# Layer 3 of a four-layer routed network: moving the small copies of chunks two to four from VectorE to ScalarE

## The chip, the cores and the metric

The kernel runs on one NeuronCore of a Trainium2 chip. Five engines work on their own instruction queues and meet through semaphores: TensorE (matrix products; PE in the rows, its weight loads PEld), VectorE (DVE), ScalarE (ACT), GpSimd (POOL) and SyncE (SP), which issues the DMAs. The metric is the device time of one execution in microseconds; the figure of a kernel is the median of its runs. The rows below come from one profiled execution.

## The reference, cut to what matters

The input `x` is 8 sequences of 128 positions with 128 features. Four layers each add something to `x`. The change is inside the last one, which is a tanh recurrence followed by a mixture of experts with three routers:

```python
# recurrence over the 128 positions, 8 sequences side by side
next_h = tanh(x_t @ Wx + b + prev_h @ Wh)
# mixture on h (1024 rows of 128 features), 12 experts, top 3 of each router
x_addr = h @ P_w.T                                    # 64 address features
dw1, dw2, dw3 = [route(x_addr @ U.T) for U in (U1, U2, U3)]   # softmax over the top 3, zero elsewhere
hid = gelu(sum_e dw1[:, e] * (h @ W1[e].T))           # 512 hidden features
y   = sum_e dw2[:, e] * (hid @ W2[e].T) + dw3 @ b2
x   = x + y
```

## The kernel before, in words

The 128 positions are cut into four chunks of 32 positions, so a chunk is 256 tokens (two tiles of 128). Layer 3's mixture is done chunk by chunk by a function `l3` that every engine has under the same name; the text calls `l3(0)` to `l3(3)` the first to fourth pass. While a pass computes the mixture of its own chunk, it also prepares the routing of the next chunk (where `route_next` is true, the first three passes), and in the first two passes TensorE and ScalarE also carry 32 steps of the recurrence, one small product and one tanh per step, woven between the large products. A row of the trace leaves out digits in names: `l3_in` is `l_in` there, `x3_c` is `x_c`, `hid3` is `hid`.

One pass on TensorE is written out in order:
- 48 groups of three products (hidden layer, output `U`, 24 groups for each half of the hidden features), with a recurrence step after every third group. After group 8 stands the address product of the next chunk (`l3_address`: `M <- l_in, l_pT`), after group 14 its score products (`l3_scores`: `M <- addr, l_uT`).
- four products that put the bias mixture and the residual `x3_c` into the bank `M[0]` (the sums).
- six groups of twelve products (output layer, output `Y`, two tiles by three groups of four experts), with recurrence steps between. The two `Y` banks alternate, so group j waits until VectorE has taken group j-2 (`y_free`).

VectorE in a pass, in order: `mix2` (the second router's weights), `l3_gather` (the next chunk's recurrent state, copied from `h3` into `l3_in` with tokens reordered from position-major to sequence-major), `l3_address` (the address out of `M[0]` into `addr`), `l3_scores`, the ranking and the softmax, which end in `turned`; then the sums out of `M[0]` into `acc_a`, `l3_residual` (the next chunk's residual from `x3` into `x3_c`, reordered in the same way), `l3_weights` (`dwT_third`), and then six rounds j, each of four adds of a `Y` bank into `acc_a` and one `l3_scale` (two experts' weights times `l3_in`, into `gated`).

ScalarE in a pass, in order: 16 recurrence tanhs, with the routing's tanh and the Gelu and rounding of the first hidden half after the eighth and those of the second half after the sixteenth; then the other 16 tanhs with the six `scaled_high` (the rounded part of each `l3_scale` result, `scaled_hi`). GpSimd subtracts to get the remainders `scaled_lo` and `hid_lo`. TensorE needs the pair j of `scaled` before the groups 2j+1 and 2j+2 of the next pass.

SyncE waits for `turned`, stores the first router's weights to DRAM in four DMAs (`dw <- turned`), waits for them, loads them back spread over all partitions (`l_bc <- dw`), and sends `acc_a` out.

`m_free` and `m_full` count the uses of the two `M` banks in one sequence, `l3_ready` counts gather and residual alternately, `rnn_h` counts recurrence steps.

Of the kernel before, what the change touches and what calls it, by code (L numbers as in the profile page):

```python
# [8 lines left out]
ACT = mybir.ActivationFunctionType  # L9
# [3 lines left out]
B, T, D = 8, 128, 128  # L13
CT = 32
CHUNKS = T // CT
N = CT * B
TILES = N // P
# [6 lines left out]
DA = 64  # L24
# [108 lines left out]
M_PRO, M_L3 = 2, 3  # L133
# [9 lines left out]
M0_L3 = M_PRO + len(X)  # L143
# [7 lines left out]
def at(start, n):  # L151

    return slice(start, start + n)
# [19 lines left out]
def adaln_ffn_program(nc, a, out):  # L173
    with ExitStack() as ctx:
        def sb(name, shape, dtype=F32, scope=ctx):
            return scope.enter_context(nc.sbuf_tensor(name, shape, dtype))
# [4 lines left out]
        def psum(name):  # L181
            return ctx.enter_context(nc.psum_tensor(name, [P, 512], F32))

        def sem(name):
            return ctx.enter_context(nc.semaphore(name))
# [32 lines left out]
        h3 = sb("h3", [P, B + T * B])  # L218
        xT = h3[:, B:]
        x3 = sb("x3", [P, T * B])  # L220
# [8 lines left out]
        acc_a = sb("acc_a", [P, TILES, D])  # L229
# [69 lines left out]
        l3_in, x3_c, addr = sb("l3_in", [P, N])[:, :], sb("x3_c", [P, N])[:, :], sb("addr", [DA, N])[:, :]  # L299
# [39 lines left out]
        M = [psum("M0"), psum("M1")]  # L339
# [12 lines left out]
        m_full, m_free = sem("m_full"), sem("m_free")  # L352
# [18 lines left out]
        rnn_pre, rnn_h = sem("rnn_pre"), sem("rnn_h")  # L371
        l3_consts, l3_ready, out_done = sem("l3_consts"), sem("l3_ready"), sem("out_done")
# [215 lines left out]
        def _(sc):  # L588
# [78 lines left out]
            def softmax_tanh(count, n, r=R12):  # L667
                sc.wait_ge(soft_gap, count)
                nc.scalar.activation(r[1][:, 0:n], r[5][:, 0:n], ACT.Tanh, scale=0.5).then_inc(soft_tanh, 1)
# [98 lines left out]
            def scaled_high(c, j):  # L768
                sc.wait_ge(weighted_full, c * (E3 // 2) + j + 1)
                nc.scalar.activation(scaled[0][:, 2 * j:2 * j + 2, :].rearrange("p e n -> p (e n)"), weighted[:, j % 2, :],  # L770
                                     ACT.Copy).then_inc(scaled_hi, 1)


            def l3(c, step, route_next):
                for half in range(2):
                    for s in range(8):
                        step(half * 8 + s)
                    if half == 0 and route_next:
                        softmax_tanh(2 * CHUNKS + c + 2, TILES * NR3 * E3, R3)
                    sc.wait_ge(u_full, U0_L3 + c * 2 + half + 1)  # L780
                    sc.wait_ge(y_full, Y0_L3 + c * Y_L3)
                    nc.scalar.activation(gated[:, half, :], U[half][:, :], ACT.Gelu).then_inc(l3_hid, 1)
                    sc.wait_ge(l3_hid, 2 * c + half + 1)
                    nc.scalar.activation(hid3[0][:, half, :], gated[:, half, :], ACT.Copy).then_inc(l3_hid_hi, 1)
                n = 0
                for j in range(E3 // 2 + 1):
                    for q in range(4 if j < E3 // 2 else 0):
                        n += 1
                        if n % 3 != 0:
                            step(16 + n - n // 3 - 1)  # L790
                    if route_next and j:
                        scaled_high(c + 1, j - 1)
# [8 lines left out]
        def _(dve):  # L801
            own = OwnOrder(dve, dve_own)
            v = nc.vector
# [9 lines left out]
            def stt(out, in0, scalar, in1, op0, op1):  # L813
                return v.scalar_tensor_tensor(out=out, in0=in0, scalar=scalar, in1=in1, op0=op0, op1=op1)  # L814
# [7 lines left out]
            def by_tile(bank):  # L822
                return bank[:, 0:TILES * D].rearrange("p (i d) -> p i d", i=TILES)
# [34 lines left out]
            def softmax_terms(count, g, n, r=R12):  # L858

                m = g * n  # L860
                score, sig_a, sig_b, rank, mask, gap, top, den = r
                dve.wait_ge(soft_tanh, count)
                own(ts(sig_b[:, 0:m], sig_a[:, 0:m], -1.0, ALU.mult, 1.0, ALU.add))
                own(v.reciprocal(sig_b[:, 0:m], sig_b[:, 0:m]))
                own(stt(sig_a[:, 0:m], sig_a[:, 0:m], 1.0, sig_b[:, 0:m], ALU.add, ALU.mult))
# [216 lines left out]
            def w2_low(e):  # L1082
                dve.wait_ge(w2_hi, e + 1)
                tt(l3_dn[1][:, e, :, :], l3_dn_turned[:, e, :, :], l3_dn[0][:, e, :, :], ALU.subtract).then_inc(w2_split, 1)
# [97 lines left out]
            def l3_gather(c):  # L1182

                dve.wait_ge(rnn_h, (c + 1) * CT)
                v.tensor_copy(l3_in.rearrange("p (b t) -> p b t", b=B),
                              h3[:, at(c * N + B, N)].rearrange("p (t b) -> p b t", b=B)).then_inc(l3_ready, 1)

            def l3_residual(c):
                v.tensor_copy(x3_c.rearrange("p (b t) -> p b t", b=B),
                              x3[:, at(c * N, N)].rearrange("p (t b) -> p b t", b=B)).then_inc(l3_ready, 1)  # L1190

            def l3_address(idx, bank):
                dve.wait_ge(m_full, idx + 1)
                v.tensor_copy(addr, bank[0:DA, 0:N]).then_inc(m_free, 1)
# [3 lines left out]
            def l3_scores(idx, bank):  # L1198
                dve.wait_ge(m_full, idx + 1)
                v.tensor_copy(R3[0][:, :], bank[:, 0:GR * E3]).then_inc(m_free, 1)  # L1200
                dve.wait_ge(m_free, idx + 1)
                softmax_gaps(GR, E3, R3)

            def l3_compare(parts=range(3)):
                rank_compare(R3[0], GR, E3, (l3_cmp_a, l3_cmp_b), parts)

            def l3_mask(parts=range(2)):
                rank_mask_top(GR, E3, 3, (l3_cmp_a, l3_cmp_b), R3, parts)

            def l3_weights(c):  # L1210
                dve.wait_ge(comb_ready, 2 * CHUNKS + c + (c > 0))
                turn_weights(third, third_turned, dwT_third).then_inc(third_ready, 1)
# [126 lines left out]
            def l3(c, route_next):  # L1339
                m0, y0 = M0_L3 + c * M_L3, Y0_L3 + c * Y_L3  # L1340
                own(v.tensor_copy(mix2[:, :, :], comb[:, :].rearrange("p (i r e) -> p i r e", i=TILES, r=NR3)[:, :, 1, :]))
                if route_next:
                    l3_gather(c + 1)
                    l3_address(m0, M[0])
                    l3_scores(m0 + 1, M[1])
                    l3_compare()
                    l3_mask()
                    softmax_terms(2 * CHUNKS + 2 + c, GR, E3, R3)
                    softmax_combine(GR, E3, comb, R3)
                for e in range(W2_LATE, E3 if c == 0 else 0):  # L1350
                    w2_low(e)
                sums = m0 + 2 if route_next else m0
                dve.wait_ge(m_full, sums + 1)
                if c:
                    dve.wait_ge(out_done, c * (B * 16))
                v.tensor_copy(acc_a[:, :, :], by_tile(M[0])).then_inc(m_free, 1)
                dve.wait_ge(m_free, sums + 1)
                if route_next:
                    l3_residual(c + 1)
                    l3_weights(c + 1)  # L1360
                for i in range(TILES):
                    for g in range(E3 // 4):
                        j = i * (E3 // 4) + g
                        dve.wait_ge(y_full, y0 + j + 1)
                        for e4 in range(4):
                            e = 4 * g + e4
                            ins = stt(acc_a[:, i, :], Y[j % 2][:, e4 * D:(e4 + 1) * D], mix2[:, i, e:e + 1], acc_a[:, i, :],
                                      ALU.mult, ALU.add)
                            if e4 < 3:
                                own(ins)  # L1370
                            else:
                                ins.then_inc(y_free, 1)
                                dve.wait_ge(y_free, y0 + j + 1)
                        if route_next:
                            l3_scale(c + 1, j)
# [6 lines left out]
        def _(pe):  # L1382
            def mm(out, lhsT, rhs, start=True, stop=True, shared=False):
                return nc.tensor.matmul(out, lhsT, rhs, start=start, stop=stop, skip_group_check=shared)  # L1384
# [10 lines left out]
            def wait_m(idx):  # L1395
                pe.wait_ge(m_free, idx - 1)
# [251 lines left out]

            def l3_address(c, idx, bank):
                pe.wait_ge(l3_ready, 2 * c + 1)  # L1650
                wait_m(idx)
                mm(bank[0:DA, 0:N], l3_pT[:, :], l3_in).then_inc(m_full, 1)

            def l3_scores(addr_idx, idx, bank):
# [140 lines left out]
```

## Time and profile before

| what | value |
|---|---|
| time, median of 3 runs | 628.16 us (627.53 to 628.94) |
| time of the profiled execution | 626.46 us |
| its span, first to last instruction | 624.7 us |
| TensorE busy | 600.5 us, 96% of the span |
| VectorE busy | 348.1 us, 56% |
| ScalarE busy | 286.8 us, 46% |
| GpSimd busy | 110.7 us, 18% |
| granted TensorE clock | 0.996 |

The profiled execution's time is 1.8 us above its span: what lies before the first and after the last instruction. The four passes of layer 3 stand at about 457 to 501, 501 to 545, 545 to 589 and 589 to 625 us of the span.

### The profile page before, as it was taken

Reading aid. Unit: us, or ns where it says so; the run is one execution under the profiler, and the core shown is the slowest. Engines: PE = TensorE matmul, PEld = TensorE weight load, DVE = VectorE, ACT = ScalarE, POOL = GpSimd, SP = SyncE. Lnnn points to the kernel's source line nnn. Section 1 sums busy time; section 2 is a strip of 40 time slices with the busy share of each in tenths; the row PEclk is TensorE's granted clock in tenths of the full one; section 3 lists DMA queues with packets and bytes.
Section 4 is the critical chain, followed back from the end, with each engine's and each line's share of the span. In section 5 each row is a group of like instructions: output and inputs, shape, how many; then the busy total and the mean of one; then the engine's idle time right before and its main releaser. Section 6 shows DMA issues by size and latency. Waiting matters only on the chain.

```text
span 624.7 us, 12422 instructions
## 1 busy us (share of the span) xinstructions
PE 600.5 (96%) x4526; PEld 560.9 (90%) x4526; DVE 348.1 (56%) x1221; ACT 286.8 (46%) x955; POOL 110.7 (18%) x328
## 2 busy tenths in 40 slices
PE   8899999999999999999999999998999999998996
PEld 7688788889999999999999999998989899897895
DVE  4874656755464454455554562158847764765514
ACT  3275645646655456454554556646813332311110
POOL 3044111111111111111111110000301311312310
PEclk8999999999999999999999999999999999999999
DMA  8998000000000000000000000191102002002000
GB/s 254 371 279 136 1 1 2 2 2 1 2 2 1 2 1 2 2 2 1 2 1 2 2 1 3 38 166 49 56 1 102 7 5 103 5 5 103 9 1 8
DMA packets 47477, 26.98 MB, mean 43 GB/s; under 512 B 28424, under 2 KB 42680, under 8 KB 46904
## 3 DMA queue, kind: packets, MB, share of 16 engines
q1 hardware_dynamic: 45392, 25.71, 15.4%
q10 hardware_dynamic: 2024, 0.48, 0.4%
q8 instruction: 36, 0.59, 0.4%
q14 instruction: 25, 0.20, 0.1%
HBM read 25.61 MB, written 0.57 MB: 42 GB/s over the span
## 4 chain that ended last, share of the span: by engine, by line
PE 78%; DVE 13%; ACT 3%; issue 2%; DMA 1%; SPq 0%; POOL 0%; DVEq 0%; POOLq 0%
PE Y L1384 31%; PE U L1384 28%; PE HH L1384 8%; PE ZR L1384 7%; PE M L1384 5%; DVE acc_a L814 3%; DVE gated L806 1%; DMA l_bc<-dw 1%; ACT gated L648 1%; DVE rank L846 1%; DVE acc_b L814 1%; DVE rh L814 1%; DVE cmp_a L806 0%; DMA dw<-turned 0%; DVE fresh L814 0%
## 5 line engine op out<-in xcount | busy, mean ns | idle before, releaser
L1384 PE MATMUL Y<-l_dn,gated 128*128 128x128 f32 x1152 | 162.8, 284 | 1.6 <-DVE acc_a L814 0.9
L1384 PEld LDWEIGHTS Y<-l_dn,gated 128*128 128x128 f32 x1152 | 141.2, 192 | 3.0 <-issue 1.7
L648 ACT ACTIVATE gated<-U,b1T 128x256 f32<-128x256 f32 x256 | 106.6, 473 | 0.0
L1384 PE MATMUL U<-l_x_hi,l_up_hi 128*128 128x256 f32 x256 | 82.8, 323 | 1.0 <-DVE l_x_lo L806 1.0
L630 ACT ACTIVATE h<-ZR,rnn_b 128x8 f32<-128x8 f32 x128 | 34.2, 267 | 92.0 <-PE ZR L1384 89.7
L814 DVE SCALAR_TENSOR_TENSOR fresh<-zr_s,cand 128x8 f32<-128x8 f32 x128 | 21.4, 167 | 94.6 <-ACT cand L626 92.2
L1384 PE MATMUL U<-l_x_hi,l_up_lo 128*128 128x256 f32 x256 | 72.0, 281 | 0.0
L1384 PE MATMUL U<-l_x_lo,l_up_hi 128*128 128x256 f32 x256 | 72.0, 281 | 0.0
L550 POOL TENSOR_SCALAR zh<-zr_s 128x8 f32<-128x8 f32 x128 | 25.7, 201 | 251.7 <-ACT zr_s L622 251.7
L626 ACT ACTIVATE cand<-HH 128x8 f32<-128x8 f32 x128 | 22.7, 177 | 96.3 <-PE HH L1384 96.3
L1384 PE MATMUL U<-scaled_hi,l_up_hi 128*128 128x256 f32 x192 | 58.0, 302 | 1.4 <-POOL scaled_lo L566 1.4
L1384 PE MATMUL U<-scaled_hi,l_up_lo 128*128 128x256 f32 x192 | 54.3, 283 | 0.0
L1384 PE MATMUL U<-scaled_lo,l_up_hi 128*128 128x256 f32 x192 | 54.2, 282 | 0.0
L1384 PEld LDWEIGHTS HH<-rh,gru_u 128*128 128x128 f32 x256 | 39.1, 189 | 13.5 <-DVE rh L814 12.4
L1384 PEld LDWEIGHTS U<-l_x_hi,l_up_hi 128*128 128x128 f32 x256 | 48.7, 190 | 1.5 <-DVE l_x_lo L806 1.1
L1384 PEld LDWEIGHTS U<-l_x_hi,l_up_lo 128*128 128x128 f32 x256 | 48.7, 190 | 0.0
L1384 PEld LDWEIGHTS U<-l_x_lo,l_up_hi 128*128 128x128 f32 x256 | 48.3, 189 | 0.0
L1384 PEld LDWEIGHTS ZR<-h,rnn_w 128*128 128x128 f32 x256 | 41.0, 190 | 7.5 <-ACT h L630 5.1
L1384 PE MATMUL ZR<-h_gru,gru_u 128*128 128x8 f32 x256 | 47.1, 256 | 0.0
L1384 PE MATMUL HH<-rh,gru_u 128*128 128x8 f32 x256 | 40.4, 230 | 5.2 <-DVE rh L814 4.3
L814 DVE SCALAR_TENSOR_TENSOR acc_a<-Y,mix,acc_a 128x128 f32<-128x128 f32 x96 | 33.6, 350 | 20.4 <-PE Y L1384 17.7
L1384 PEld LDWEIGHTS HH<-h_gru,gru_u 128*128 128x128 f32 x256 | 39.5, 191 | 4.6 <-DVE h_gru L814 3.6
(263 smaller groups left out, 1202.0 us busy)
## 6 DMA issues: line engine op xcount, KB each, us to landing
l_bc<-dw SPq DMA_DIRECT2D x4, 1536.0 KB, 6.3
stage<-L_ffn_W_dram SPq DMA_DIRECT2D x4, 768.0 KB, 10.6
w_raw<-L_ffn_W_dram SPq DMA_DIRECT2D x12, 256.0 KB, 6.8
l_up_raw<-L_ffn_W_dram SPq DMA_DIRECT2D x1, 2048.0 KB, 9.4
l_up_raw<-L_ffn_w_dram SPq DMA_DIRECT2D x1, 2048.0 KB, 14.9
l0f_up<-L_ffn_w_dram SPq DMA_DIRECT2D x1, 768.0 KB, 7.0
l0f_dn<-L_ffn_w_dram SPq DMA_DIRECT2D x1, 768.0 KB, 8.6
x<-x_dram SPq DMA_DIRECT2D x1, 512.0 KB, 4.0
```

Source lines behind the costliest of these rows:

```text
L550: own(nc.gpsimd.tensor_scalar(zh[:, :], zr_s[:, 0, :], -0.5, 0.5, ALU.mult, ALU.add))
L626: nc.scalar.activation(cand[:, :], HH[:, at(N + step % CT * B, B)], ACT.Tanh).then_inc(gru_cand, 1)
L630: nc.scalar.activation(h3[:, at((step + 1) * B, B)], ZR[:, at(step % CT * B, B)], ACT.Tanh, bias=rnn_b[:, 0:1]).then_inc(rnn_h, 1)
L648: last = nc.scalar.activation(gated[:, n % 4, h * N:(h + 1) * N], U[n % 2][:, h * N:(h + 1) * N], ACT.Gelu, bias=b1T[:, col:col + 1])
L806: return v.tensor_tensor(out=out, in0=in0, in1=in1, op=op)
L814: return v.scalar_tensor_tensor(out=out, in0=in0, scalar=scalar, in1=in1, op0=op0, op1=op1)
L846: own(v.tensor_reduce(out=grp(rank, g, n), in_=ca, axis=AX.X, op=ALU.add))
L1384: return nc.tensor.matmul(out, lhsT, rhs, start=start, stop=stop, skip_group_check=shared)
```

## The change

Four kinds of VectorE copies go to ScalarE: the three gathers of the next chunk's state, the three address copies, the four copies of the sums, and the three residual copies. The first chunk's gather, address copy and residual copy, which belong to the layer before, stay on VectorE. In ScalarE's queue the gather stands first in a pass, ahead of the first recurrence tanh; the address copy stands behind the third tanh; sums and residual stand behind the second hidden half's rounding and ahead of the seventeenth tanh. VectorE now waits on `m_free` for ScalarE's copy of the sums before it goes on to `l3_weights`. On TensorE the address product waits for one more free bank count, so that all earlier uses of both banks are done.

```diff
             def l3(c, step, route_next):                       # ScalarE
+                m0 = M0_L3 + c * M_L3
+                sums = m0 + 2 if route_next else m0
+                if route_next:
+                    sc.wait_ge(rnn_h, (c + 2) * CT)
+                    nc.scalar.activation(l3_in.rearrange("p (b t) -> p b t", b=B),
+                                         h3[:, at((c + 1) * N + B, N)].rearrange("p (t b) -> p b t", b=B),
+                                         ACT.Copy).then_inc(l3_ready, 1)
                 for half in range(2):
                     for s in range(8):
                         step(half * 8 + s)
+                        if route_next and (half, s) == (0, 2):
+                            sc.wait_ge(m_full, m0 + 1)
+                            nc.scalar.activation(addr, M[0][0:DA, 0:N], ACT.Copy).then_inc(m_free, 1)
...
                     nc.scalar.activation(hid3[0][:, half, :], gated[:, half, :], ACT.Copy).then_inc(l3_hid_hi, 1)
+                sc.wait_ge(m_full, sums + 1)
+                if route_next:
+                    sc.wait_ge(m_free, m0 + 2)
+                if c:
+                    sc.wait_ge(out_done, c * (B * 16))
+                nc.scalar.activation(acc_a[:, :, :], M[0][:, 0:TILES * D].rearrange("p (i d) -> p i d", i=TILES),
+                                     ACT.Copy).then_inc(m_free, 1)
+                if route_next:
+                    nc.scalar.activation(x3_c.rearrange("p (b t) -> p b t", b=B),
+                                         x3[:, at((c + 1) * N, N)].rearrange("p (t b) -> p b t", b=B),
+                                         ACT.Copy).then_inc(l3_ready, 1)
...
                 if route_next:                                  # VectorE
-                    l3_gather(c + 1)
-                    l3_address(m0, M[0])
                     l3_scores(m0 + 1, M[1])
...
-                dve.wait_ge(m_full, sums + 1)
-                if c:
-                    dve.wait_ge(out_done, c * (B * 16))
-                v.tensor_copy(acc_a[:, :, :], by_tile(M[0])).then_inc(m_free, 1)
                 dve.wait_ge(m_free, sums + 1)
                 if route_next:
-                    l3_residual(c + 1)
                     l3_weights(c + 1)
...
             def l3_address(c, idx, bank):                       # TensorE
                 pe.wait_ge(l3_ready, 2 * c + 1)
-                wait_m(idx)
+                if c:
+                    pe.wait_ge(m_free, idx)
+                else:
+                    wait_m(idx)
                 mm(bank[0:DA, 0:N], l3_pT[:, :], l3_in).then_inc(m_full, 1)
```

## Rows read from the trace of the kernel before

**Rows 1.** The page's busy time of each engine, share of span, instructions.

```profile
PE 600.5 (96%) x4526; PEld 560.9 (90%) x4526; DVE 348.1 (56%) x1221; ACT 286.8 (46%) x955; POOL 110.7 (18%) x328
```

**Rows 2.** Chain that ended last, start of the second pass: start us, us, what.

```profile
502.30 0.70 DVE gated L806
...
503.65 0.16 ACT h L630
...
503.86 0.39 PE ZR L1384 x2
...
505.06 0.58 PE M L1384 x2
...
508.43 0.56 PE M L1384 x4
```

**Rows 3.** ScalarE in order of time, second pass: start us, us, instruction [idle before].

```profile
503.02 0.63 ACT L770 ACTIVATE scaled_hi<-gated 128x512 fp32r<-128x512 f32 x1 [2.05 <-DVE gated L806]
503.56 0.25 ACT L630 ACTIVATE h<-ZR,rnn_b 128x8 f32<-128x8 f32 x1
...
524.80 0.63 ACT L784 ACTIVATE hid_hi<-gated 128x512 fp32r<-128x512 f32 x1
526.07 0.27 ACT L630 ACTIVATE h<-ZR,rnn_b 128x8 f32<-128x8 f32 x1 [0.63 <-PE ZR L1384]
```

**Rows 4.** All instruction groups by shape, ScalarE: busy us, mean ns.

```profile
L770 ACT ACTIVATE scaled_hi<-gated 128x512 fp32r<-128x512 f32 x18 | 11.3, 626 | 21.9 <-DVE gated L806 21.9
...
L782 ACT ACTIVATE gated<-U 128x512 f32<-128x512 f32 x8 | 4.7, 593 | 24.2 <-PE U L1384 24.2
...
L682 ACT ACTIVATE l_in<-M 128x256 f32<-128x256 f32 x4 | 1.5, 383 | 1.3 <-PE M L1384 1.3
```

**Rows 5.** The tile l_in: duration ns min/median/max, first and last start, shapes.

```profile
L1152 DVE CAST l_x_hi<-l_in x4: 294/294/294, 178.2 to 415.5; 128x256 fp32r<-128x256 f32 x4
...
L1185 DVE COPY l_in<-h x4: 403/409/427, 404.1 to 547.8; 128x256 f32<-128x256 f32 x4
```

**Rows 6.** Who waited for whom, third pass: us in total, times, longest.

```profile
PE Y L1384 <- DVE acc_a L814: 1.7, 1, 1.7
...
PE U L1384 <- POOL scaled_lo L566: 1.4, 1, 1.4
...
PEld M L1384 <- DVE l_in L1185: 0.2, 1, 0.2
```

**Rows 7.** All engines in order of time, start of the third pass.

```profile
547.72 0.63 ACT L770 ACTIVATE scaled_hi<-gated 128x512 fp32r<-128x512 f32 x1 [2.05 <-DVE gated L806]
...
548.27 0.65 PE L1384 MATMUL M<-l_in,l_pT 128*64 128x256 f32 x2
...
548.42 1.28 POOL L566 TENSOR_TENSOR scaled_lo<-gated,scaled_hi 128x512 fp32r<-128x512 f32 x1 [1.38 <-ACT scaled_hi L770]
...
549.42 0.28 PE L1384 MATMUL U<-scaled_hi,l_up_lo 128*128 128x256 f32 x1
...
549.54 0.28 PE L1384 MATMUL U<-scaled_lo,l_up_hi 128*128 128x256 f32 x1
549.76 0.38 PE L1384 MATMUL U<-scaled_hi,l_up_hi 128*128 128x256 f32 x1
```

**Rows 8.** VectorE in order of time, third pass.

```profile
547.80 0.41 DVE L1185 COPY l_in<-h 128x256 f32<-128x256 f32 x1
...
565.36 0.42 DVE L1356 COPY acc_a<-M 128x256 f32<-128x256 f32 x1 [4.11 <-PE M L1384]
565.82 1.54 DVE L1189 COPY x_c<-x 128x256 f32<-128x256 f32 x1
...
568.11 1.51 DVE L814 SCALAR_TENSOR_TENSOR acc_a<-Y,mix,acc_a 128x128 f32<-128x128 f32 x4
573.05 0.69 DVE L806 TENSOR_TENSOR gated<-l_bc,l_in 128x512 f32<-128x512 f32 x1 [3.43 <-DMA l_bc<-dw]
```

**Rows 9.** Waits of SyncE's queue, the three passes: us, times, longest.

```profile
SPq L474 <- DMA dw<-turned: 4.1, 3, 2.1
```

## What the change should do to the time, worked out before it was run

> **What bounds the kernel now.** I read the page first: TensorE is busy 96% of the span, VectorE and ScalarE about half [rows 1]. So an edit outside TensorE counts only where TensorE waits, or where a chain through other engines ends in such a wait. Next I followed the chain of waits through layer 3. In the first two passes it stays on TensorE, but at the start of the second pass it leaves it: the last `l_scale` result of VectorE (from 502.30), its rounding on ScalarE, the first recurrence tanh behind it, and then the second recurrence step on TensorE at 503.86 [rows 2]. The same moment in ScalarE's own order shows the two instructions back to back: rounding at 503.02, tanh at 503.56 [rows 3]. There ScalarE's queue is what TensorE waits for.
>
> Then I read the waits of the third pass, the only one with routing work but without recurrence products to cover it. TensorE waits there 0.2 us for `l_in`, 1.7 us for a free `Y` bank and 1.4 us for GpSimd's remainder [rows 6]. The last two come from one chain: scores, ranking, store and reload of the weights, and then VectorE's rounds, the first of which sits 3.43 us idle for the reload [rows 8]. The reader should see that in this pass everything from the address product on is one chain, so a delay of the gather reaches the end undiminished, while VectorE's work between the ranking and the reload is free.
>
> **The gather, moved.** VectorE copies it in 0.409 us (median) [rows 5]. No row shows ScalarE doing it. The nearest are its 128x512 copy, 0.626 us, and its 128x512 and 128x256 Gelu from a bank, 0.593 and 0.383 us [rows 4]; taking the difference of the last two, 0.21, off the first gives 0.41 us for 256 elements. That is the value I use. Ends: 0.25, the 8-element tanh [rows 3], and 0.63, as if it cost as much as 512 elements [rows 4]; the farthest row is the 1.54 us of VectorE's own residual copy in the third pass [rows 8], which I keep out of the likeliest case because all 18 of ScalarE's rounding copies average 0.626 [rows 4].
>
> So duration hardly changes; the place in the queue does. VectorE did the gather behind its last `l_scale` while ScalarE rounded that result. Now it stands behind the rounding, on ScalarE.
>
> - First pass: ScalarE has no work between its last early rounding and the first tanh. Cost nothing; if that idle time were gone, it would be one gather ahead of a tanh, as in the next line.
> - Second pass: rounding at 503.02, gather at 503.56 where the tanh was, and the tanh follows. Two adjacent instructions overlap by 0.63 - 0.54 = 0.09 us [rows 3], so the tanh moves by 0.41 - 0.09 = 0.32 us, and so does the recurrence step for which TensorE already waits. TensorE is the chain from there on: +0.32 us.
> - Third pass: rounding starts at 547.72, so the gather starts at about 548.26 and ends at 548.67; VectorE's ended at 547.80 + 0.41 = 548.21, and the address product began 0.06 later, at 548.27 [rows 7, 8]. It moves to 548.73, +0.46 us. Two groups later TensorE now waits for GpSimd, whose remainder ends at 549.70: that product starts 0.22 after its predecessor, where the one before stands 0.12 behind its own [rows 7]. These 0.10 us vanish when TensorE comes later. Net +0.36 us, on the chain that I just called undiminished.
>
> With 0.25 instead of 0.41 the two terms are 0.16 and 0.20, with 0.63 they are 0.54 and 0.58, with 1.54 they are 1.45 and 1.49.
>
> A row and a rule about the step of this copy: the gather reads every eighth float; VectorE's copy with that step takes 0.409 us, its rounding of as many adjacent elements 0.294 [rows 5], a ratio of 1.39. At the same ratio ScalarE's gather takes 0.57 us and the terms are 0.48 and 0.52. The Trainium skill, SBUF — State Buffer, section "Door 1: The DMA port swizzle", says that memory lines are 16 bytes and that each access which moves to another line pays a penalty; a step of 32 bytes does so at every element. It gives no size; an estimate that lets the penalty double the 0.41 makes the gather 0.82 us and the sum 1.50.
>
> **The address copy.** 2.79 us lie between the end of the address product at 505.64 and the start of the score products at 508.43 [rows 2]. The third tanh (0.27 us, as in rows 3) and a copy of at most 0.63 fit. Queued behind its wait is the fourth tanh, whose step TensorE issues after the address product anyway. Cost nothing; without this cover, at most one copy a pass.
>
> **Sums and residual.** In the second pass ScalarE idles 0.63 us before the seventeenth tanh [rows 3]. Two copies of 0.41 with overlap, started at 524.80 + 0.54 = 525.34, end their claim on the queue at 525.98, before the tanh's 526.07. With a residual of 0.63 the tanh would be 0.13 late, twice over both passes, if nothing covers it. In the third and fourth pass no tanh stands behind them. The waits added there (sums, score bank, the outputs of the pass before) are met by then or by the very product that VectorE waited for; on VectorE `l3_weights` and the first add stand behind the new wait, and in the third pass 3.43 us of idle time follow [rows 8]. TensorE's stricter bank wait concerns copies of a pass earlier. Cost nothing. No DMA is moved.
>
> **VectorE's time.** In the third pass 0.42 + 1.54 us of copies go away before the first add at 568.11 [rows 8]. Worth nothing, because the round behind that add still waits for the reload.
>
> **Sum.** 0.32 + 0.36 = +0.68 us: 627.14 us on the scale of the profiled execution (626.46, its span and the 1.8 us around it), which lies 1.7 us under the median of the runs. On the scale of the median, 628.16 + 0.68 = 628.8 us. What a measurement of this kernel can tell from no change is about 0.2%, 1.26 us.
>
> **The rivals.**
>
> *Hidden.* The gather costs ScalarE less than 0.25 us more queue time, or TensorE makes the delays good elsewhere. For it: the terms are small, and TensorE's starts follow modelled ends. Against: both places show a wait already [rows 2, 6]. Time: 628.2 us.
>
> *Slow strided read, slower than before.* Place: the gather at the two boundaries. Price: the gather's time less 0.09 in the second pass and less 0.05 in the third, as the two terms above are made, so the sum is twice the gather's time minus 0.14. It decides from a gather of 0.70 us on, where the sum passes 1.26 us. At 0.63 the sum is 1.12 us, 629.3; at 1.54 it is 2.94 us, 631.1. For it: a step costs VectorE 39% [rows 5]. Against: that is far from the 70% that it takes. The skill's rule on lines, above, belongs to this case; it has no size that settles it.
>
> *Freed VectorE, faster.* If the first add and its successors in the third pass waited for the two copies, 1.96 us would come off and 626.9 us would be left. Against: the reload ends the wait, 3.43 us after VectorE is ready [rows 8]; it decides only if the reload lands that much earlier. For it: the residual copy's 1.54 us against 0.41 for the like gather [rows 8]. The Trainium skill, SBUF — State Buffer, section "Who interferes with whom", says that a VectorE copy and a GpSimd instruction can lock each other out while ScalarE waits for no one; the 1.54 us agree.
>
> *A shorter store.* SyncE's three waits for its own store are 4.1 us in total, the longest 2.1 [rows 9], so the others average 1.0. If the long one, in the third pass's chain, is chance, 1.1 us come off: 628.8 - 1.1 = 627.7 us.
>
> **How the numbers follow.** Forecast (+0.4 to +1.1) 0.58, hidden 0.15, slow read 0.14, shorter store 0.07, freed VectorE 0.06. Of the slow read about 0.09 lie over the bound of 1.26 us, and of the forecast's upper end with the scatter of the runs another 0.06: slower 0.15. Faster: the freed VectorE's 0.06 and a little of the short store, 0.07. The rest, 0.78, is within 0.2%. Range: below to 627.4, the shorter store with some scatter, leaving the freed VectorE out; above to 630.2, a gather of about 1.1 us (sum 2.06), leaving the farthest row out.
>
> **What would show it.** Right: a gather of about 0.41 us on ScalarE directly behind the rounding in both passes, the second recurrence step of the second pass 0.3 us later against the product before it, TensorE's wait for `l_in` in the third pass at about 0.66 us instead of 0.20, the waits of 1.7 and 1.4 us unchanged. Wrong: a gather over 0.7 us; a seventeenth tanh that TensorE waits for; a store or reload in the third pass that differs by more than 1 us; or VectorE's first round in the third pass no longer waiting for the reload.

## The result, and the profile after

| | before | after |
|---|---|---|
| median of all 20 runs, us | 627.55 | 629.58 |
| ratio after to before, 95% interval | | 1.0030 (1.0017 to 1.0044) |
| profiled execution, us | 626.46 | 631.07 |
| its span, us | 624.7 | 629.3 |
| its mean granted clock | 0.996 | 0.989 |

Ratios here and below leave out the runs in which the whole program ran at a clock of about 0.96. The change costs 0.30%, 1.9 us with an interval of 1.1 to 2.8. The median lies inside the range 627.4 to 630.2, 0.8 us above the forecast of 628.8. The cost is past the 0.2% (1.26 us) that the prediction took as no change, though its interval reaches below that.

The two profiled executions are 4.6 us apart, more than the medians are, so they can't be subtracted as wholes. Layer 3 begins 4.55 us later in the one of after, behind code that the change doesn't touch; the last section shows where the time went. I therefore measure inside layer 3, from the start of the first pass's address product to the start of the third pass's score copy. The chain that ended last gives both ends: start us, us, what. Before:

```profile
460.38 0.58 PE M L1384 x2
...
552.05 0.24 DVE score L1200
```

After, with what stands at the start of the second and third pass:

```profile
464.93 0.58 PE M L1398 x2
...
506.85 0.70 DVE gated L827
507.58 0.63 ACT scaled_hi L770
508.21 0.56 ACT l_in L779
508.77 0.16 ACT h L630
508.97 0.39 PE ZR L1398 x2
...
510.17 0.58 PE M L1398 x2
...
552.13 0.69 DVE gated L827
552.85 0.63 ACT scaled_hi L770
553.48 0.57 ACT l_in L779
554.09 0.65 PE M L1398 x2
...
557.75 0.24 DVE score L1221
```

The gather, which wasn't on the chain in [rows 2], now stands on it twice, between the rounding and the tanh and between the rounding and the address product. From the first pass's address product to the third pass's score copy it was 91.67 us and is 92.82 us: +1.15. Half of it comes at the second pass: its address product, at 505.06 in [rows 2], came 44.68 us after the first pass's and now comes 45.24 after it, +0.56.

ScalarE in order of time, the places of [rows 3], and the sums behind them:

```profile
507.58 0.63 ACT L770 ACTIVATE scaled_hi<-gated 128x512 fp32r<-128x512 f32 x1 [2.05 <-DVE gated L827]
508.11 0.65 ACT L779 ACTIVATE l_in<-h 128x256 f32<-128x256 f32 x1
508.67 0.24 ACT L630 ACTIVATE h<-ZR,rnn_b 128x8 f32<-128x8 f32 x1
...
530.43 0.37 ACT L800 ACTIVATE acc_a<-M 128x256 f32<-128x256 f32 x1
530.70 0.70 ACT L803 ACTIVATE x_c<-x 128x256 f32<-128x256 f32 x1
531.29 0.26 ACT L630 ACTIVATE h<-ZR,rnn_b 128x8 f32<-128x8 f32 x1
532.30 0.27 ACT L630 ACTIVATE h<-ZR,rnn_b 128x8 f32<-128x8 f32 x1 [0.75 <-PE ZR L1398]
```

The four moved copies, one line from the view of each tile (duration ns min/median/max, first and last start):

```profile
L779 ACT ACTIVATE l_in<-h x3: 652/653/742, 458.0 to 553.4; 128x256 f32<-128x256 f32 x3
L787 ACT ACTIVATE addr<-M x3: 363/364/377, 466.4 to 554.8; 64x256 f32<-64x256 f32 x3
L800 ACT ACTIVATE acc_a<-M x4: 366/366/367, 485.2 to 608.4; 128x256 f32<-128x256 f32 x4
L803 ACT ACTIVATE x_c<-x x3: 700/717/728, 485.5 to 571.5; 128x256 f32<-128x256 f32 x3
```

The two copies that read every eighth float, gather and residual, take 0.65 and 0.72 us; the two that read adjacent floats out of a bank take 0.36. The first is the number that the prediction lacked.

The waits of the third pass, beside [rows 6] (us in total, times, longest; PE is TensorE's wait with a product, PEld with a weight load):

```profile
PE U L1398 <- POOL scaled_lo L566: 1.5, 1, 1.5
...
PEld M L1398 <- ACT l_in L779: 0.9, 1, 0.9
...
PE Y L1398 <- DVE acc_a L835: 0.6, 1, 0.6
```

The weight load's wait for `l_in` went from 0.2 to 0.9 us and the one for GpSimd stayed (1.4, now 1.5). The wait for a free `Y` bank fell from 1.7 to 0.6. That isn't shown to be the work of the moved copies: it goes with a shorter store. SyncE's waits for its own store of the weights were shorter in this execution, 3.1 us over three passes against 4.1 in [rows 9], the longest 1.1 against 2.1.

```profile
SPq L474 <- DMA dw<-turned: 3.1, 3, 1.1
```

VectorE's first round in the third pass still waits for the reload, 2.35 us where it was 3.43 [rows 8]:

```profile
577.60 0.69 DVE L827 TENSOR_TENSOR gated<-l_bc,l_in 128x512 f32<-128x512 f32 x1 [2.35 <-DMA l_bc<-dw]
```

So in the two profiled executions the +1.15 of the gather and the -1.0 of one store cancel: from the first address product to the end of the span it is 164.32 us before (624.7 - 460.38) and 164.37 after (629.3 - 464.93). Read without the store, this profile would say that the change costs nothing. The marks after the experiments compare like with like.

### The profile page after: what moved, and what is told of

Its sections match the earlier page's. It is cut to its first block, busy times and chain, and to the rows that moved or that the text cites. A ratio compares the mean times of both kernels' runs of the same rounds, so it can differ in the third digit from the quotient of the medians.

```text
span 629.3 us, 12426 instructions
## 1 busy us (share of the span) xinstructions
PE 604.7 (96%) x4526; PEld 565.2 (90%) x4526; DVE 342.3 (54%) x1208; ACT 292.0 (46%) x968; POOL 110.2 (18%) x328
## 4 chain that ended last, share of the span: by engine, by line
PE 78%; DVE 13%; ACT 4%; issue 2%; DMA 1%; POOL 0%; SPq 0%; DVEq 0%; POOLq 0%
PE Y L1398 30%; PE U L1398 27%; PE HH L1398 8%; PE ZR L1398 7%; PE M L1398 5%; DVE acc_a L835 3%; DVE gated L827 1%; DMA l_bc<-dw 1%; ACT gated L648 1%; DVE rank L867 1%; DVE acc_b L835 1%; DVE rh L835 1%; DVE cmp_a L827 0%; DVE fresh L835 0%; ACT cand L626 0%
```

## The experiments

The theory after the result: the cost is the gather's duration on ScalarE, paid at both pass starts, about 1.15 us. Rivals: one of the other three copies or the new waits cost something; the excess is the clock and not the change; what counts is the place in ScalarE's queue, whatever the copy's duration. The first four kernels ran as one series beside 34 counted runs of before, the other four as a second one beside 23. For each, "score copy" is the distance used above, which needs no comparison of whole spans.

**The changed kernel again.**

> The changed kernel once more, beside the kernel before on one chip. Queue theory: the gather of 0.65 us ahead of the first tanh and ahead of the address product costs 0.55 + 0.59 = 1.14 us, so the ratio is 1.0018 where the granted clocks of the two are alike, and from the start of layer 3's products to the third pass's address product 92.5 us pass instead of 91.2. Clock theory: the 1.9 us between the medians are mostly lower granted clocks ahead of layer 3, which the change does not touch; then the fast runs differ by as much as their clocks do, and a run at 0.995 or above takes about 627.5 us. Copies theory: the other three copies cost the remaining 0.7 us; then the ratio is 1.003 at equal clock.

Ratio 1.0028 (1.0014 to 1.0041). The profiled execution, at a clock of 0.998, took 626.62 us; its first address product starts at 460.43, its score copy at 553.26: 92.83 us. The cost repeats, to 0.01 us in the trace, at a clock as high as before's.

**The gather back on VectorE, the other three copies on ScalarE.**

> The changed kernel with only the gather back on VectorE; address copy, sums and residual stay on ScalarE. Queue theory: no difference from the kernel before (ratio 1.000, within 0.1%), 91.2 us to the third pass's address product, TensorE's wait for l_in there back at 0.2 us. Copies theory: 0.7 us or more stay (ratio 1.001 or above), and the trace shows a tanh or a hidden half that TensorE waits for.

```diff
             def l3(c, step, route_next):                       # ScalarE
-                    sc.wait_ge(rnn_h, (c + 2) * CT)
-                    nc.scalar.activation(l3_in.rearrange(...), h3[...].rearrange(...), ACT.Copy).then_inc(l3_ready, 1)
...
                 if route_next:                                  # VectorE
+                    l3_gather(c + 1)
                     l3_scores(m0 + 1, M[1])
```

Ratio 1.0003 (0.9989 to 1.0016), score copy at 91.66 us, against 91.67 before. Its chain, with the gather gone from it:

```profile
462.49 0.58 PE M L1394 x2
...
507.18 0.58 PE M L1394 x2
...
550.38 0.64 PE M L1394 x2
...
554.15 0.24 DVE score L1216
```

Address copy, sums, residual and all the changed waits together neither cost nor give anything up to the score copy, and in time nothing beyond the interval.

**The gather alone on ScalarE, the rest as before** (with the stricter bank wait on TensorE).

> The kernel before with only the gather on ScalarE, and with TensorE's stricter wait for the banks, which this order needs. Queue theory: the whole effect, +1.1 us at equal clock (ratio 1.0018), 92.5 us to the third pass's address product. Copies theory: half of it or less.

```diff
 before, with
+                    nc.scalar.activation(l3_in.rearrange(...), h3[...].rearrange(...), ACT.Copy).then_inc(l3_ready, 1)
...                                                              # VectorE
-                    l3_gather(c + 1)
```

Ratio 1.0018 (0.9997 to 1.0039), on only 8 runs; score copy at 92.72 us, +1.05. The gather took 652 ns; the prediction's formula (twice its time minus 0.14) would give 1.16. The interval reaches from nothing to over 2 us, so here the trace decides and not the time.

**A gather of adjacent elements.** It leaves out the reordering of tokens, so the mixture gets the state in the wrong order; everything else is as in the changed kernel.

> The changed kernel, but ScalarE's gather reads its 256 elements one after the other and leaves the tokens in the order of positions, so layer 3's second to fourth chunks are computed on tokens in another order. If the step of 32 bytes in the read is what makes the gather slow, it takes about 0.41 us instead of 0.65, the two delays are 0.32 and 0.36, and 92.0 us pass to the third pass's address product (ratio 1.0011 at equal clock). If a copy on ScalarE from this buffer takes 0.65 us anyway, nothing changes from the changed kernel.

```diff
-                    nc.scalar.activation(l3_in.rearrange(...), h3[...].rearrange(...), ACT.Copy)
+                    nc.scalar.activation(l3_in, h3[:, at((c + 1) * N + B, N)], ACT.Copy)
```

```profile
L779 ACT ACTIVATE l_in<-h x3: 399/399/485, 455.4 to 550.5; 128x256 f32<-128x256 f32 x3
```

0.399 us: the value that the prediction had taken, 0.41, is that of a copy without a step. Ratio 1.0009 (0.9996 to 1.0023), score copy at 92.33 us, +0.66. The prediction's formula, twice the gather minus 0.14, gives 0.66 with 0.399 and 1.17 with 0.653. Place in the queue and duration both count, as the formula has them.

**The gather ahead of the last rounding, into a second buffer.** There ScalarE waits for VectorE's last `l_scale` anyway.

> The changed kernel with two buffers for the gathered state (the second one is a buffer of layer 0 that is long dead), so that ScalarE can gather for the second and third pass ahead of the last rounding of the pass before, in its idle 2 us, and not behind it. The same four copies, the same slow read of 0.65 us. Queue theory: the place was the whole price, so the 1.14 us go, and TensorE's old wait of 0.2 us for l_in goes too: ratio to the kernel before 0.999 to 1.000, and 87.7 us from the first to the third pass's address product, where the kernel before has 87.9 and the changed one 89.2. Rival, slow copy theory: the stepped copies cost wherever they stand (by the recurrence's tanhs behind them); then the ratio stays at 1.002 or above.

```diff
+        l3_ins = l3_in, c0[1][:, :]
...
                 if route_next and c == 0: gather(1)             # gather(k) writes l3_ins[k % 2]
...                                                              # round j, ahead of its scaled_high
+                    if j == E3 // 2 and c + 2 < CHUNKS:
+                        gather(c + 2)
```

ScalarE in order of time, end of the second pass:

```profile
546.65 0.62 ACT L771 ACTIVATE scaled_hi<-gated 128x512 fp32r<-128x512 f32 x1
547.17 0.70 ACT L777 ACTIVATE c_odd<-h 128x256 f32<-128x256 f32 x1
549.37 0.63 ACT L771 ACTIVATE scaled_hi<-gated 128x512 fp32r<-128x512 f32 x1 [1.49 <-DVE gated L833]
```

The gather takes as long as ever, 0.70 us, but 1.49 us of idle time still follow it. Score copy at 91.79 us, +0.12; ratio 1.0005 (0.9984 to 1.0026). TensorE no longer waits for the state, only 0.2 us more for the remainder: the cover that the gather lacked was there, one instruction earlier in the same queue. The ratio alone couldn't tell this from a cost of 1 us; the score copy does.

**The scores of the third pass earlier, all else as before.** This asks how much of the third pass's chain is a matter of order.

> The kernel before, with the score products of the third pass behind group 10 instead of 14. If the third pass is one chain from the address product to the fourth pass, four groups of 0.355 us come off it: 1.3 to 1.4 us, ratio 0.9978, and TensorE's wait for a Y bank in that pass goes. If a delay or gain there is hidden, the ratio is 1.000.

```diff
-                            if n == 14 and route_next:
+                            if n == (10 if c == 2 else 14) and route_next:
```

Ratio 0.9987 (0.9967 to 1.0007); score copy at 90.05 us, -1.62, where 1.3 to 1.4 was expected. The wait for a `Y` bank is gone from the third pass. The ratio's interval reaches past 1 and doesn't settle it.

**The early gather, with the third pass's address product behind group 3 and its scores behind group 6.** With the state ready before the pass starts, the address product can move up, which it couldn't in the kernel before.

> The two buffers of the early gather, and in the third pass the address product behind group 3 (its copy on ScalarE ahead of the last rounding of the second pass) and the scores behind group 6. The chain starts about 3.5 us earlier than in the kernel before; what can be won is the sum of TensorE's waits in that pass that depend on it, 0.2 + 0.1 for the gather, 0.6 to 1.7 for the Y bank and 0.7 of the 1.4 for the remainder (the rest follows from the last round behind TensorE itself): 1.6 to 2.7 us, ratio 0.9957 to 0.9975. If ScalarE's copies ahead of the last rounding delay that rounding, the wait for the remainder grows instead and less than 1 us is left.

```diff
+                        if c == 1:                                            # ScalarE, behind gather(c + 2)
+                            take_address(m0 + M_L3)
...
-                            if n == 8 and route_next:                         # TensorE, address
+                            if n == (3 if c == 2 else 8) and route_next:
...
-                            if n == 14 and route_next:                        # scores
+                            if n == (6 if c == 2 else 14) and route_next:
```

Ratio 0.9969 (0.9945 to 0.9992), about 1.9 us: inside the 1.6 to 2.7 us that was expected, and faster than the kernel before. The changed kernel wasn't in this series; it was slower than before in both measurements of it. VectorE in the third pass:

```profile
551.12 0.23 DVE L1232 COPY score<-M 128x72 f32<-128x72 f32 x1 [1.17 <-PE M L1409]
...
570.00 1.51 DVE L846 SCALAR_TENSOR_TENSOR acc_a<-Y,mix,acc_a 128x128 f32<-128x128 f32 x4 [0.74 <-PE Y L1409]
571.73 0.69 DVE L838 TENSOR_TENSOR gated<-l_bc,c_odd 128x512 f32<-128x512 f32 x1 [0.22 <-DMA l_bc<-dw]
```

The score copy comes 88.61 us after the first address product (462.51), -3.06, and the reload that held the first round for 3.43 us in [rows 8] holds it for 0.22. So about 2 us of the 3 reach the end: with the same short store the reload's wait was 2.35 us in the changed kernel, and the 2.35 - 0.22 = 2.13 that went is what an earlier score copy took from it; behind it VectorE waits for TensorE.

**Adjacent reads, stepped writes.** The same permutation, walked in the other order.

> The changed kernel, but ScalarE's gather reads adjacent elements and writes with the step (every 32nd element), which gives the same result. If only a stepped read is slow, the gather takes about 0.40 us as with a dense read and write; if a stepped write is as slow, 0.65 us.

```diff
-                    nc.scalar.activation(l3_in.rearrange("p (b t) -> p b t", b=B), h3[...].rearrange("p (t b) -> p b t", b=B), ...)
+                    nc.scalar.activation(l3_in.rearrange("p (b t) -> p t b", b=B), h3[...].rearrange("p (t b) -> p t b", b=B), ...)
```

```profile
L779 ACT ACTIVATE l_in<-h x3: 624/639/722, 455.3 to 550.5; 128x256 f32<-128x256 f32 x3
```

0.639 us, score copy at 92.65 us, +0.98. The gather takes nearly as long with the step on the side that writes. The formula would give 1.14 with 0.639. Most of the difference is that the first tanh starts 0.44 us after this gather does, where it was 0.56 in the changed kernel, so that the second pass's address product comes only 0.41 us later than before. This kernel ran once, 629.20 us, so there is no ratio.

**Time and clock.** Each run has its mean granted clock, so the rival "clock" can be tested. In each series I laid straight lines of one common slope through time against clock, one line for each kernel. A thousandth of the clock is worth 0.33 us in the first series (74 runs) and 0.31 in the second (51). What then separates a kernel from before at equal clock (± is half of the 95% interval), beside what the trace's score copy says:

| kernel | at equal clock, us | score copy, us |
|---|---|---|
| changed kernel again | +1.14 ± 0.48 | +1.16 |
| gather back on VectorE | -0.11 ± 0.51 | -0.01 |
| gather alone | +1.69 ± 0.56 | +1.05 |
| gather of adjacent elements | +0.68 ± 0.51 | +0.66 |
| gather early | +0.12 ± 0.60 | +0.12 |
| scores early | -1.17 ± 0.57 | -1.62 |
| routing early | -2.13 ± 0.59 | -3.06 |

The clock is not the rival that explains the cost: at equal clock 1.14 ± 0.48 us remain, beside the gather's 1.15 in the trace. The mean clock was 0.9927 in the repeat's runs and 0.9935 in before's, which accounts for 0.3 us more; whether the change has any part in that, nothing here shows. The gather alone stands 0.6 us above what its trace shows, on eight runs. How often the store was long in runs without a profile is not known; that could be worth up to 1 us, and is not shown to be the reason.

**To the end of the chain, like with like.** The last long stretch of `Y` products in the fourth pass takes 16.37 us in all ten profiled executions, so its start is a second mark, behind store and reload. Before and after:

```profile
603.54 16.37 PE Y L1384 x72
```

```profile
608.10 16.37 PE Y L1398 x72
```

From the first address product to it, where the long store (SyncE's wait of 2.0 or 2.1 us) fell on the third pass: 143.16 us before, 144.01 with the gather alone, 144.02 with stepped writes. Where the store was short: 142.06 with the gather back on VectorE, 143.17 and 143.26 in the two executions of the changed kernel, 142.53 with adjacent elements, 141.96 with the gather early, 140.67 with scores early, 140.23 with routing early. The granted clock is 1.00 over the whole distance in every one. So the gather costs 144.01 - 143.16 = 0.85 us with a long store, and 1.11 to 1.20 with a short one: its delay passes store and reload, whole or for the greater part. Against 142.06, scores early gains 1.39 us and routing early 1.83. The long store itself is worth 143.16 - 142.06 = 1.10.

## Why the prediction came out as it did

- **Direction and place: right.** The chain of after shows the gather at the two places named, and only there. In the first pass the stretch from the last products of the layer before (455.93, now 460.48) to the address product is 4.45 us in both.
- **The gather's duration: the term that was mis-sized.** It was taken as 0.41 us, from the difference of two Gelus off a copy; none of those three rows reads with a step. It measured 0.653. By the prediction's own working the second-pass term is then 0.653 - 0.09 = 0.56 (measured 0.56), and the third pass's address product moves by 0.653 + 0.05 = 0.70. Measured: it starts 1.24 us after the rounding does, where it was 0.55 in [rows 7], so 0.69. Then 0.12 came back before the score copy, where 0.10 was foretold. Sum 0.56 + 0.69 - 0.12 = 1.13, or 1.15 between the marks, against 0.68.
- **The row that should have been weighed more.** VectorE's step factor of 1.39 was written beside the value and gave 0.57 and a sum of 1.00. On ScalarE the factor is 0.652 / 0.399 = 1.63. The Trainium skill, SBUF — State Buffer, section "Door 1: The DMA port swizzle", speaks of 16-byte lines and a penalty for each access to a new one; the two experiments with and without the step agree with it in sign, and put the size at 0.25 us over 256 elements, about 1 ns for each, on the reading side and at 0.24 on the writing side. Both steps, 32 and 128 bytes, are longer than such a line; no run has a shorter one, so the line itself isn't tested. VectorE with the same step took 0.41 [rows 5], 0.12 more than its rounding of adjacent elements, and as much as its copy of adjacent floats out of a bank, 0.42 [rows 8]; how much of it is the step, no run shows.
- **The rival "slow strided read": its mechanism was right, its threshold nearly reached.** It was to decide from 0.70 us on. At 0.65 its formula gives 1.17, and 1.15 was measured between the marks; in the gather alone and with stepped writes it gives 0.11 and 0.16 too much. By the trace the cost stayed under the bound of 1.26 us, by the runs' 1.9 us it came out over it.
- **The number in the range: in part luck.** The forecast put +0.68 on a median of three runs, 628.16. Over 20 runs that kernel's median is 627.55, on which the same sum would have been 628.2; the too high base made up 0.6 us of what the change costs beyond 0.68. The traced +1.15 lies just above the forecast's own +0.4 to +1.1.
- **Address copy, sums, residual, waits: nothing that shows, as foretold.** The seventeenth tanh of the second pass starts 531.29 - 508.67 = 22.62 us after the first, before it was 526.07 - 503.56 = 22.51 [rows 3]: 0.11 late, against 0.13 allowed for. The next tanh waits for TensorE again, and with the gather left on VectorE the score copy comes 0.01 us earlier than before.
- **VectorE's freed time: worth nothing, as foretold.** Its first round in the third pass waits for the reload as before.
- **The rival "a shorter store" came true beside the cost, and by chance as far as ten executions tell.** The store was long in the profiled executions of before and of two experiments (gather alone, stepped write) and short in the other seven, that of after among them; no edit touches it, and the kernel with stepped writes, which differs from the changed kernel in the walk of one copy only, has it long. It hid the whole cost in the profiled execution of after. A change of the store by more than 1 us was one of the prediction's signs of being wrong; it was about 1.0, and the `Y` wait, which was to stay at 1.7, went with it.

What stays open is 0.5 us or so between the 1.4 us by which the changed kernel's runs exceed before's on average in the repeat's series (of which clock takes 0.3) and the 1.9 us of the first measurement, whose runs of before have no clocks listed. The intervals cover it.

## What to carry to other kernels

Before a copy moves to another engine, look for a row of that engine with the same step between elements, and if there is none, treat the step as a cost of its own: here it was 0.25 us of 0.65, while the old engine's row, 0.41, gave no sign of it. A copy with early inputs belongs in front of the instruction that its queue waits with, not behind it; one place earlier the same copy of 0.70 us left 0.12 of the 1.15 us. And compare two profiles between marks inside the stage in question, since one transfer's 1 us by chance and the few us by the clock are as large as such a change or larger.

## What the runs showed of the hardware that was not expected

- **Dense copies on ScalarE.** 256 adjacent elements took 399 ns. The Trainium skill, ScalarE: Activation LUTs, section "What ACT_TABLE_LOAD costs", gives 186 ns plus 0.833 ns for each element, 399 ns, for an activation with constant scale and bias: it agrees. The section's formula has no term for a step, and with the step the measured time is 0.25 us above it.
- **SyncE waits about 1.0 or 2.1 us for the same small store**, the four DMAs of `dw <- turned`. Of 30 such waits, three passes in ten executions, 27 were 1.0 or 1.1 and three 2.0 or 2.1, all three in the third pass; nothing that I read in the traces says which it will be.
- **The clock falls in stretches that no edit touches.** From 95 to 100 us of the span, before and after (us, then busy time of PE, PEld, DVE, ACT and POOL, each with its count, then granted clock, DMA share, GB/s). Before:

```profile
95.00:100.00 5.00, 5.00 (x41) 4.67 (x39) 2.20 (x12) 2.23 (x9) 0.80 (x4) 1.00 0.01 3
```

After:

```profile
95.00:100.00 5.00, 5.00 (x22) 4.82 (x22) 1.52 (x6) 1.38 (x6) 0.40 (x2) 0.50 0.00 0
```

TensorE is busy for all 5 us in both, but at 0.50, the 1.2 GHz level, it starts 22 products in place of 41. In the 5 us ahead TensorE was busy for 4.51 us in both, at 1.00 before and 0.88 after; what started the fall no run shows. This stretch is a part of the 4.55 us ahead of layer 3. In pieces of 20 us up to 460, the clock of after is below that of before from 40 to 60 (0.91), 80 to 100 (0.84) and 100 to 120 (0.99), where before's is 1.00, and equal elsewhere. An estimate from these shares is 0.09 + 0.16 + 0.01 of 20 us each, 5.2 us if TensorE were busy throughout. In the repeat's profiled execution, the same code at a mean clock of 0.998 where this one had 0.989, layer 3 begins as early as before.
